# A filler matmul for TensorE once the side work of an attention loop has run out

### What does this kernel compute?

```python
x = L0_attn_x                                   # (4, 8192, 1024) float32
xn = _layernorm(x, axis=-1)
# attention: 16 heads of 64, rms-normed q and k with rope
qkv = jnp.einsum('bnc,cd->bnd', xn, w_qkv).reshape(B, N, 3, NUM_HEADS, HEAD_DIM)
...
logits = jnp.einsum('bqhd,bkhd->bhqk', q, k)
attn = jax.nn.softmax(logits, axis=-1)
out = jnp.einsum('bhqk,bkhd->bqhd', attn, v).reshape(B, N, C)
s = jnp.einsum('bnc,cd->bnd', out, w_proj) + b_proj
# feed-forward, int weights dequantized by 1/127, HIDDEN = 3072
gate = jnp.einsum('bsd,hd->bsh', xn, wg)
up = jnp.einsum('bsd,hd->bsh', xn, wu)
g = _silu(jnp.einsum('bsh,dh->bsd', jax.nn.silu(gate) * up, wd))
x = x + s * g
```

### What was edited?

The choice of `ps_a` in the feed-forward is removed, with the flag `prep_done`: its matmuls always go to `ps_b`. Once both generators have run out, every call of `pump()`, so every step, issues one matmul of the constant `zeros` (weights 128x128, 512 columns) into `ps_a`. Its result is not read.

```diff
--- before.py
+++ after.py
@@ -592,21 +592,17 @@
                     ev_sg1_free = et0
                     bank["b"]["r"] = et0
                     yield
-                    psu = ps_a if prep_done[0] else ps_b
-                    bnu = "a" if prep_done[0] else "b"
                     for c in range(NC):
-                        wu2 = ([eu_, ev_xnf[sl], bank[bnu]["r"]] +
-                               ([et0] if psu is ps_b else [])) if c == 0 else ()
-                        evu = mm(psu[:, :], wub[ws][:, c * 128:(c + 1) * 128],
+                        wu2 = [eu_, ev_xnf[sl], et0] if c == 0 else ()
+                        evu = mm(ps_b[:, :], wub[ws][:, c * 128:(c + 1) * 128],
                                  xnf[sl][c][:, :], c == 0, c == NC - 1, waits=wu2,
                                  inc="pe" if c == NC - 1 else None)
-                    bank[bnu]["w"] = evu
+                    bank["b"]["w"] = evu
                     ev_wu_free[ws] = evu
-                    evh = dv(lambda e, hh=hh, psu=psu: e.tensor_tensor(
-                        out=hbuf[hh][:, :], in0=psu[:, :], in1=sg1[:, :],
+                    evh = dv(lambda e, hh=hh: e.tensor_tensor(
+                        out=hbuf[hh][:, :], in0=ps_b[:, :], in1=sg1[:, :],
                         op=ALU.mult),
                         waits=[et0, evu, ev_h[hh]] + ev_deq_tail)
-                    bank[bnu]["r"] = evh
                     ev_sg_free = evh
                     ev_sg1_free = evh
                     ev_h[hh] = evh
@@ -615,10 +611,8 @@
                 ev_wd_free = [ev_wg_free[0], ev_wg_free[1], ev_wu_free[0]]
                 evd_last = None
                 for dd in range(NC):
-                    if prep_done[0] and dd % 2 == 0:
-                        psd, bname = ps_a, "a"
-                    else:
-                        psd, bname = ps_b, "b"
+                    psd = ps_b
+                    bname = "b"
                     wdl = []
                     for seg in range(3):
                         buf = (wgb[0], wgb[1], wub[0])[seg]
@@ -670,7 +664,6 @@
                 ev_wg_free = [evd_last, evd_last]
                 ev_wu_free = [evd_last, evd_last]
 
-        prep_done = [False]
         gen_prep = prep_pairs()
         gen_ffn = ffn_units()
         gen_holder = [gen_ffn]
@@ -770,9 +763,20 @@
             next(gen_prep)
         npump = [0]
         gens = [gen_prep, gen_ffn]
+        gdone = [False]
+        dfirst = [True]
+
+        def keepwarm():
+            w = [bank["a"]["r"]] if dfirst[0] else ()
+            dfirst[0] = False
+            mm(ps_a[:, 0:512], zeros[:, 0:128], zeros[:, 0:512], True, True,
+               waits=w)
 
         def pump():
             npump[0] += 1
+            if gdone[0]:
+                keepwarm()
+                return
             r = npump[0] % 4
             if r == 1:
                 g, h = gens[0], gens[1]
@@ -783,13 +787,11 @@
             try:
                 next(g)
             except StopIteration:
-                if g is gens[0]:
-                    prep_done[0] = True
                 try:
                     next(h)
                 except StopIteration:
-                    if h is gens[0]:
-                        prep_done[0] = True
+                    gdone[0] = True
+                    keepwarm()
         ev_kvqf = None
         ev_pfree = [None, None, None]
         ev_ost_free = None
```

### What does the profiler show before the change?

One profiled execution on the slowest core, in us unless ns is written; L12 is line 12 of the kernel. 1 busy time (PEld: TensorE's weight loads), 2 busy tenths in 40 slices (PEclk: granted clock), 3 DMA queues, 4 the chain that ended last, 5 costly groups with the idle time before them and its releaser, 6 DMA issues.

```text
span 10195.6 us, 105780 instructions; the slowest of 8 cores (10089.0 to 10195.6 us)
## 1 busy us (share of the span) xinstructions
PE 6541.0 (64%) x37008; PEld 2210.5 (22%) x37008; DVE 3391.7 (33%) x5281; ACT 4975.9 (49%) x5281; POOL 12.9 (0%) x28
## 2 busy tenths in 40 slices
PE   0022222888777778778777777777776566777732
PEld 0011111222222222222222222222222122222211
DVE  1144433333343333442343333433333333111122
ACT  0000000665665665665666655656654445878810
POOL 0000000000000000000000000000000000000000
PEclk9955555777887787888888988888887777888866
DMA  5511122112221122112212221122111111000033
GB/s 161 156 61 60 60 73 82 53 51 74 62 70 53 60 64 81 48 57 79 71 47 73 68 76 58 57 69 79 56 53 59 43 66 40 2 23 3 2 110 105
DMA packets 526053, 655.00 MB, mean 64 GB/s; under 512 B 76004, under 2 KB 370916, under 8 KB 520420
## 3 DMA queue, kind: packets, MB, share of 16 engines
q1 hardware_dynamic: 522084, 606.29, 19.0%
q0 software_dynamic: 3456, 41.94, 1.0%
HBM read 530.59 MB, written 117.44 MB: 64 GB/s over the span
## 4 chain that ended last, share of the span: by engine, by line
PE 42%; DVE 18%; ACT 15%; DMA 12%; issue 8%; SPq 5%; DVEq 0%; ACTq 0%; POOL 0%; POOLq 0%
PE ps_b L238 12%; ACT big L857 10%; PE ps_s L238 9%; PE ps_a L238 9%; PE ps_pv L238 8%; SPq L233 5%; PE ps_z L238 5%; DVE zi L907 4%; DMA big<-ropes 3%; DMA big<-x_fm 2%; ACT big L581 1%; DVE big L575 1%; ACT big L578 1%; DMA big<-wgT 1%; DMA big<-wuT 1%
## 5 line engine op out<-in xcount | busy, mean ns | idle before, releaser
L857 ACT ACTIVATE big<-ps_s,cbias 128x1024 bf16<-128x1024 f32 x4096 | 4255.3, 1140 | 2061.3 <-PE ps_s L238 2037.5
L238 PE MATMUL ps_s<-big 64*128 64x512 bf16 (+1 forms) x8704 | 1869.9, 419 | 913.4 <-ACT big L857 613.3
L238 PE MATMUL ps_pv<-big 128*64 128x512 bf16 x8192 | 1808.6, 438 | 66.7 <-ACT big L857 66.7
L238 PE MATMUL ps_b<-big 128*128 128x512 bf16 x4608 | 1294.0, 437 | 8.7 <-DMA big<-wd_bf 8.7
L238 PE MATMUL ps_a<-big 128*128 128x128 bf16 (+1 forms) x5632 | 796.8, 308 | 615.4 <-DMA big<-ropes 594.8
L238 PEld LDWEIGHTS ps_s<-big 64*128 64x128 bf16 (+1 forms) x8704 | 501.7, 94 | 2221.7 <-issue 2168.9
L238 PE MATMUL ps_z<-big,onesb 128*1 128x512 bf16 x8192 | 851.9, 406 | 0.0
L238 PEld LDWEIGHTS ps_pv<-big 128*64 128x64 bf16 x8192 | 463.0, 109 | 1126.3 <-issue 1126.3
L238 PEld LDWEIGHTS ps_a<-big 128*128 128x128 bf16 x5632 | 454.8, 112 | 921.7 <-issue 844.3
L238 PEld LDWEIGHTS ps_b<-big 128*128 128x128 bf16 x4608 | 462.6, 108 | 722.3 <-issue 448.7
L387 DVE COPY big<-ps_a 128x512 f32<-128x512 f32 x192 | 132.5, 690 | 1152.9 <-PE ps_a L238 1152.9
(11 more groups left out here) (110 smaller groups left out, 3550.5 us busy)
## 6 DMA issues: line engine op xcount, KB each, us to landing
big<-xn_scr SPq DMA_DIRECT2D x1088, 128.0 KB, 2.5
big<-x_fm SPq DMA_DIRECT2D x192, 256.0 KB, 4.0
big<-wg_bf SPq DMA_DIRECT2D x192, 256.0 KB, 3.6
big<-wu_bf SPq DMA_DIRECT2D x192, 256.0 KB, 3.9
big<-wd_bf SPq DMA_DIRECT2D x192, 256.0 KB, 3.6
big<-ropec SPq DMA_DIRECT2D x128, 256.0 KB, 3.3
big<-ropes SPq DMA_DIRECT2D x128, 256.0 KB, 4.1
xn_scr<-big SPq DMA_DIRECT2D x128, 128.0 KB, 1.7
```

Of the source, the lines that this page charges most:

```text
L238: return e.matmul(o, l, r, start=st, stop=sp, tile_position=tp)
L857: ev_exp[c] = ac(lambda e, c=c, so=so, p=p: e.activation(out=pr6(c), in_=ps_s[:, so:so + 1024], func=AF.Exp, bias=cbias[:, p:p + 1], scale ...
```

### How fast was the old version?

| | |
|---|---|
| time before | 10235.77 us, median of 2 runs (10153.57 to 10317.97) |
| profiled execution | 10197.13 us |
| its span, slowest core | 10195.6 us (the cores: 10089.0 to 10195.6 us) |
| mean granted TensorE clock | 0.794 on that core, 0.809 as the median of cores 0 to 3 |
| PE busy | 6541.0 us (64%) in 37008 matmuls |
| ACT busy | 4975.9 us (49%), 4255.3 us of it in 4096 exponentials |
| DVE busy | 3391.7 us (33%) |
| matmuls into `ps_b` | 4608, 1294.0 us |
| matmuls into `ps_a`, projections | 5632, 796.8 us |

### Did it help?

Slower: a run takes 1.3% more time than it did.

The kernel with the change takes 10354.98 us (median of 11 executions, 10251.29 to 10616.89), the kernel before 10204.39 us (median of 10, 10123.54 to 10479.55). The ratio is 1.0131 with a 95% interval of 1.0078 to 1.0183: slower by 1.3%, about 134 us. The medians contain executions in which one die ran at a lower clock; the ratio leaves them out, and the kernel with two fillers in every step, which had no others, is not compared by its whole time.

The account below looks back on a forecast made before the run. In the last 1,080 us ScalarE's exponential sets the pace until the extra matmuls make TensorE the limit. The sum was 10,195 + 110 + 26, less a little for overlap, about 10,320 us, range 10,190 to 10,420 us.

Parts of the forecast that it names:

- the feed-forward half of the diff changes nothing: Feed-forward work: all of it already runs on the second accumulator bank, so this half changes nothing the kernel executes.
- The spare time and the length of a filler: Attention tail, two steps: TensorE has 0.37 us spare, two zero matmuls of 0.31 us want 0.62, overdrawing by 0.25 us.
- the half-clock term: After each of 13 query-tile ends, clock 0.50: each extra matmul costs its whole length, roughly 2 us a tile, 26 us.
- nothing comes off, since the fillers stand behind the wait: Reciprocal wait: TensorE still idles and the clock still falls, so no gain; at best 30 us if it did not.
- an overlap of the filler with the weight load: Whole sum: a little taken off because the extra matmul overlaps with the weight load; no separate size given.
- the first term: Steady steps of the tail: 440 pairs of steps, each 0.25 us over the spare time, cost 110 us.
- The way to a loss of over 2%: Tail: extra matmul costs 0.45 us with unhidden load, 0.53 us in two steps, 233 us, time 10,455 us; chance 0.07.

### Why was the prediction right, and which of its terms were off?

The main cause of the measured 1.3% is that the filler asks for more time than TensorE has to spare. In the last 1,080 us of the attention loop of the kernel before, two attention steps took 2.01 us, paced by the exponential on ScalarE, and TensorE could have started its next group 0.37 us sooner. Two fillers take 0.64 us. TensorE became the pace maker, two steps took 2.28 us, and a query tile of 64 steps grew from 79.9 to 88.6 us. A kernel with a filler in only every second step had 2.01 us again and tiles of mostly 79.9 to 81.1 us; one with two in every step had tiles of 102.1 us.

- **That the feed-forward half of the diff changes nothing** was right: 4608 matmuls into `ps_b` and 5632 projections before and after, and 890 matmuls more in all, the fillers.
- **The spare time and the length of a filler** (0.37 us against twice 0.31) were right within 0.02: the excess was put at 0.25 us in two steps and measured 0.27, the filler being 0.32 in the stream. 440 pairs of steps make 119 us, where 110 was forecast. Both count two pairs behind each of the 13 waits that the half-clock term counts again; without these 26 pairs 112 us are left. The price could be read from one `zeros` matmul that the kernel before already had, of the same form and with other weights on both sides. The Trainium skill, TensorE: Matmul & The Clock Gate, section LDWEIGHTS (loading the stationary operand), puts a weight load in ns at its columns divided by 1.2, which makes an estimate of 107 ns for 128. By that rule, the trace is near: the load of a filler is 95 ns long there (median of 641), and 0.32 us start to start less 0.21 us for a second filler in a row leaves 0.11 us. That these 0.11 us are the load is not shown, as the second filler loads its weights too.
- **The half-clock term was mis-sized.** After each wait for the reciprocal TensorE runs at half clock, and what the fillers cost there was put at 2 us a tile, 26 us in all. Measured at the tile that both traces show near 9420 us: the fourth exponential after the wait began 8.38 us after the flush (the matmuls that had waited for the reciprocal) in the kernel before (9414.85 to 9423.23) and 9.02 us after it with the fillers (9418.97 to 9427.99), 0.64 us more. The forecast took it that each filler at 0.50 costs its whole length for as long as the clock had stayed there before. A filler did cost its length, 0.54 us at half clock (9422.26 to 9422.80), but only two of them ran there, and the clock came back sooner in this tile, about 6.6 us after the flush began and not 8.4. Windows of 0.5 us around nine waits show 13.7 us at half clock in eight of them; before it was 17.1 us in seven of nine. Which of the fillers shortened it was not isolated.
- **That nothing comes off, since the fillers stand behind the wait** was right in what sets the time: TensorE still idles 9.46 us there, and the clock still is 0.50 after it. With 40 fillers in the wait and none in the steps the clock was 1.00 after it, and a tile took 78.6 to 78.9 us. So nothing large was to be won: 1.2 us a tile, where up to 30 us in all had been thought possible.
- **The total came out nearer than its terms.** The forecast added 110 and 26 us and took about 11 us off for an overlap of the filler with the weight load: 125 us on a start of 10,195. No run shows that overlap; the filler measured 0.32 us in the stream and not less than 0.31. In the tail of the profiled core the measured terms are 112 us in the steady steps, 8 us at half clock (13 times 0.64) and 4 us of a longer wait for V, which the forecast did not have, and 123.3 us were lost there. So the first term was nearly right; that the sum agrees too is partly luck, as the 11 us taken off without a row made up for most of the 18 us too many at half clock. The profiled execution took 10,325.42 us against the forecast 10,320; the median of all is 10,354.98, inside the range of 10,190 to 10,420, and the ratio 1.0131 against a forecast 1.012.
- **The way to a loss of over 2%** needed 0.45 us for a filler. It took 0.32, so that way was not taken.

Not settled: why the clock came back later in a kernel whose fillers had 128 columns in place of 512 (20.5 us at half clock at most waits). Its steady pace was 2.01 us, and in a tile of 83.4 us all of its excess of 3.1 us lay in the first eight exponentials behind the wait. So this and not the stream is what its tiles, mostly 81.9 us, have over those of the kernel before.

### What carries over to other kernels?

Before filling an engine's idle time, measure the idle time per step at the pace maker and the length of the filler in the stream, neighbours and weight load counted; below the threshold (0.32 into 0.37 us) it is nearly free (0.6 us in a tile of 80), above it (0.64) every pair of steps pays the excess. Put a filler meant for the clock where the engine is idle long enough for the clock to fall: here that was one wait of 9 us in each tile, and the steady steps ran at 1.00 with no help. Ask also what the clock is worth: with 1.00 behind that wait a tile became 1.2 us shorter, so the fillers had nothing large to win.

### What did the runs show of the hardware?

- A `zeros` matmul of 512 columns between groups with other weights took 0.32 us, one behind another filler 0.21 us, and one of 128 columns between other groups 0.16 us, all at a granted clock of 1.00; one of 512 columns at 0.50 took 0.54 us. The 0.16 us between 512 and 128 columns are 384 columns at the 2.4 GHz of that clock.
- Forty fillers in a row took 9.9 us and not 8.5, because the granted clock was 0.62 in a window of 3 us near their start; it had already fallen by the pair just ahead of them, which took 0.61 us, where the pair at the same place of the kernel before, behind the same 1.15 us of idle time, took 0.39. The Trainium skill, TensorE: Matmul & The Clock Gate, section Loop structure matters more than you think, shows a loop whose engine waits 8 us ahead of its matmuls and then runs them at the lower clock. By that rule, the trace agrees: after the 9.08 us wait of the kernel before the windows show 0.50.
- An exponential of 128x1024 on ScalarE is 1.11 us long behind an idle time, and the next starts 1.01 us after it, so each wait between two of them costs 0.10 us beside its own length.
- The time at half clock differed between kernels with the same wait. At most waits it was 17.1 us with no filler and with 512-column fillers in every second step, 13.7 us with 512-column ones in every step, and 20.5 us with 128-column ones in every step. The amount of filler alone does not order them, and no run tells what does.
